# A GRU over 64 steps with an int8 output layer: two more groups of steps in the seven-product form, C12 ahead of C21, and the inverse scale spread by ScalarE

## The chip, the cores and the metric

The kernel runs on one core of one Trainium2 chip. The metric is the device time in microseconds (us) of one execution, the median of the runs shown. Engines are named as the profile names them: PE is TensorE's matmul, PEld its weight load, DVE is VectorE, ACT ScalarE, POOL GpSimd, SP SyncE, which here issues nearly all DMAs.

## The reference

A GRU cell runs over 64 time steps on 64 sequences, with 512 features; its hidden states go through an int8 layer with per-token scales, and the result is added to the input.

```python
def cell(h, x):
    gi = x @ W_ih + b_ih
    gh = h @ W_hh + b_hh
    i_r, i_z, i_n = jnp.split(gi, 3, axis=-1)
    h_r, h_z, h_n = jnp.split(gh, 3, axis=-1)
    r = jax.nn.sigmoid(i_r + h_r)
    z = jax.nn.sigmoid(i_z + h_z)
    n = jnp.tanh(i_n + r * h_n)
    h_new = (1.0 - z) * n + z * h
    return (h_new, h_new)
...
absmax = jnp.max(jnp.abs(x), axis=-1, keepdims=True)
scale = jnp.maximum(absmax, eps) / 127.0
q = jnp.clip(jnp.round(x / scale), -128, 127).astype(jnp.int8)
...
acc = jnp.einsum('bsk,nk->bsn', q, weight, preferred_element_type=jnp.int32)
out = acc.astype(jnp.float32) * in_scale * w_scale[:, 0] + bias
...
x = x + ffn(gru(cond_2048, x, ...))
```

## The kernel before

**Steps, pairs, trips.** A body of four steps, s = 0 to 3, is called a trip; there are 16 trips, t = 4 * trip + s. Trips 0 to 2 and the last two are written out, the others are a hardware loop. Two steps make a pair (128 rows: 64 sequences by 2 steps); pairs are numbered 0 to 31.

**A step.** PE multiplies hT by W_hh (`h_products`: ps_rz for the gates r and z, then ps_n). DVE adds gi to ps_rz (L817); ACT takes the sigmoid (`rz`); POOL makes `zh` = z * h and `omz` = 1 - z; DVE goes on with the gate n on ps_n (L823, L827, L835), ACT takes tanh, DVE multiplies by omz (L842) and adds zh (L845), which gives h. PE transposes h (L896, `transpose_h`), ACT copies the result to hT (L505), and the next step's `h_products` begin. While h is made, PE works on its fill (`wino_fill`), and between the transposition and the copy on one more product (`wino_rest`).

**The fill: gi = x @ W_ih, ahead of its use.** Each f32 operand is split in a high part and a rest (`x_hi` on ACT, `x_lo` on POOL; `wih_hi`, `wih_lo`), and one product of a 128-row chunk is three matmuls of 512 columns (hi*hi, lo*hi, hi*lo); "product" below counts these matmuls. The plain form needs 36 for a pair (`gi_matmuls`): 12 each for the two halves of the gates r and z and for n. From W_FIRST = 2 on, a trip makes gi of two pairs at once, 2 * trip + 2 and 2 * trip + 3: the gates r and z by seven block products in the place of eight (p1 to p7, 42 matmuls in the place of 48), and n plainly (`n1`, `n2`, 12 each). The block products need sums of the weights, made once (`make_t`: T1 to T4, 128x1024 each, in place in `wih`, split by ACT into `t_hi` and by POOL into `t_lo`), and sums of x for each trip (`make_s` on POOL: S3, S1, S2, S4, then `s_hi` on ACT, `s_lo` on POOL). In steps 0 to 7 POOL and ACT make these while PE does pairs 2 to 5 plainly.

DVE puts the blocks together (`wino_begin`): in step 2 p1_sum (`take_p1`) and u2, then u3; u2_step is POOL's; in step 0 of the next trip v, C21 (from p4 and u3) and C12 (from p3 and v), in step 1 C22, in step 3 C11. p3 comes ahead of p4 in PE's order. The bias sums that p1_sum and u2_step need (`add_tok_biases`, L383 to L386) are POOL's; their DMAs go into parts of `wih` that T3 leaves free.

**The output layer.** At the even steps DVE takes the reciprocal of a pair's scale (`invert`, L710), spreads it to 128 columns (`inv_wide`, L713), and PE transposes that one step later (L925). DVE quantizes in steps 0 and 2 (`quantize`, L750 to L759), PE multiplies by the int8 weights there (`ffn_products`, four matmuls), DVE scales in steps 1 and 3 (`scale_acc`), POOL adds the bias and x (`finish_y`). The int8 weights are cast once, by DVE behind step 1 (L849).

Every engine takes its instructions in the order written, and each dependence is a semaphore wait on the instruction.

Of the kernel before, what the change touches and what calls it, by code (L numbers as in the profile page):

```python
# [6 lines left out]
def gru_int8_kernel(nc, x_cols, x, cond, W_ih, W_hh, b_ih, b_hh, weight_t, w_scale, ffn_bias, out):  # L7
# [6 lines left out]
    B, T, D = x.shape  # L14
# [17 lines left out]
    with ctx:  # L32
# [40 lines left out]
        p1_sum = wih[:, 2, RZ:N0]  # L73
# [60 lines left out]
        warm_ready, x0_lo_ready = sem("warm_ready"), sem("x0_lo_ready")  # L134
        biases_ready, ffn_w_ready = sem("biases_ready"), sem("ffn_w_ready")
# [106 lines left out]
        def _(sp):  # L242
# [54 lines left out]
            load_x(2, 0)  # L297
            sp.dma_start(ffn_w8[:], weight_t.rearrange("(k p) n -> p k n", p=P)).then_inc(w8_loaded, 16)
# [55 lines left out]
        def _(pool):  # L354
# [21 lines left out]

            def split_t_lo(i, nth):
                pool.wait_ge(t_hi_ready, nth + 1)
                pool.tensor_tensor(t_lo[:, i], t_raw[i], t_hi[:, i].bitcast(F32), ALU.subtract).then_inc(t_lo_ready, 1)

            def add_tok_biases():
# [4 lines left out]
                pool.tensor_tensor(bias_step, bias_step, bias_first, ALU.subtract).then_inc(tok_biases_ready, 1)  # L386

# [18 lines left out]
            def wino_work(trip, s):  # L406
                nth = trip - W_FIRST
                if s == 0:
                    split_x_lo(2 * trip + 2, 0)
                    split_s_lo(S3, 4 * nth + 4)  # L410
                    split_s_lo(S2, 4 * nth + 4)
                elif s == 1:
                    split_x_lo(2 * trip + 3, 1)
                    split_s_lo(S1, 4 * nth + 4)
                elif s == 2:
                    split_s_lo(S4, 4 * nth + 4)
                    finish_y(pool, 2 * trip - 2, 0)
                else:
                    finish_y(pool, 2 * trip - 1, 1)
                    make_s(2 * trip + 4, nth + 1)  # L420

            def body(trip):
                for s in range(BODY):
# [3 lines left out]
                    if is_wino(trip) and s == 2:  # L427
                        pool.wait_ge(u2_ready, trip - W_FIRST + 1)
# [12 lines left out]
                    if trip < W_FIRST and s % 2 == 0:  # L441
                        split_x_lo(pair + 2, ps)
                    if s % 2 == 1:
                        finish_y(pool, pair - 2, ps)
                    if t == 0:
                        make_t(T3)
                    elif t == 1:
                        make_t(T1)
                    elif t == 2:
                        pool.wait_ge(t_ready, 2)  # L450
                        make_t(T2)
                    elif t == 3:
                        pool.wait_ge(t_ready, 3)
                        make_t(T4)
                        split_t_lo(T3, 0)
                    elif t == 4:
                        split_t_lo(T1, 1)
                    elif t == 5:
                        split_t_lo(T2, 2)
                    elif t == 6:  # L460
                        split_t_lo(T4, 3)
                        add_tok_biases()
                    elif t == 7:
                        pool.wait_ge(t_lo_ready, 4)
                        make_s(PLAIN, 0)
# [17 lines left out]
        def _(act):  # L483
# [24 lines left out]
            for piece in range(3 * K):  # L508
# [7 lines left out]
                if piece == 8:  # L516
                    split_x_hi(1, 1)
            copy_hT(0, 0)

            def body(trip):  # L520
                for s in range(BODY):
                    t = BODY * trip + s
                    pair = 2 * trip + s // 2
                    if is_wino(trip) or trip == W_LAST + 1:
                        if s < 2:
                            split_x_hi(2 * trip + 2 + s, s, trip - W_FIRST)
                        if s == 0 and is_wino(trip):
                            for i, count in ((S3, 1), (S1, 2), (S2, 3), (S4, 4)):
                                act.wait_ge(s_ready, 4 * (trip - W_FIRST) + count)
                                act.activation(s_hi[:, i], s_raw[i], ACT.Copy).then_inc(s_hi_ready, 1)  # L530
# [7 lines left out]
                    act.activation(gate, gate, ACT.Tanh).then_inc(n_ready, 1)  # L538

# [15 lines left out]
                    if isinstance(trip, int) and trip < W_FIRST:  # L555
                        if s % 2 == 0 and t > 0:
                            split_x_hi(pair + 2, s // 2)
                        if 1 <= t <= 4:
                            act.wait_ge(t_ready, t)
                            act.activation(t_hi[:, (T3, T1, T2, T4)[t - 1]], t_raw[(T3, T1, T2, T4)[t - 1]], ACT.Copy  # L560
                                           ).then_inc(t_hi_ready, 1)
# [4 lines left out]
        def _(dve):  # L566
            dve.memset(warm[:], 1.0).then_inc(warm_ready, 1)
            dve.memset(ones[:], 1.0)
# [94 lines left out]

            def wino_begin(trip, s):

                nth = trip - W_FIRST
                if s == 0:
                    if after_wino(trip):
                        make_v(nth - 1)
                        take_c21(nth - 1)  # L670
                        take_c12(nth - 1)
                    else:
                        take_gi(PLAIN - 1, 1, 0)
                    quantize(2 * trip - 2, 0, BODY * trip)
# [588 lines left out]
```

## Time and profile before

| | |
|---|---|
| median of 3 runs | 669.77 us (669.64 to 670.34) |
| profiled execution | 671.89 us, its span 668.6 us |
| mean granted TensorE clock | 0.999 |
| PE, DVE, POOL, ACT busy | 652.4, 518.6, 295.9, 137.2 us |

The span runs from the first to the last instruction of the profiled execution; its own time holds what lies around the span as well. All times of rows are counted from the span's start. The end of a matmul is modelled, so two in a row overlap in the rows; their starts tell the pace.

### The profile page before, as it was taken

What the parts mean: (1) busy time and instruction counts of PE and PEld (TensorE: products, weight loads), DVE (VectorE), ACT (ScalarE), POOL (GpSimd) and SP (SyncE); (2) the same over time, 40 slices, a digit from 0 to 9 for tenths busy, and PEclk for the clock granted to TensorE, in tenths of its full rate; (3) what the DMA queues carried; (4) which work ended last, traced back from release to release, by engine and by line L of the source; (5) the groups of instructions that cost most, each with busy time, mean ns of one, the idle gap of its engine ahead of it and who ended that gap; (6) DMA issues with size and microseconds to landing.
All of it is one profiled execution on the core that took longest, in us unless ns stands there. A gap on an engine that the chain in (4) does not pass through costs nothing.

```text
span 668.6 us, 10535 instructions
## 1 busy us (share of the span) xinstructions
PE 652.4 (98%) x3435; PEld 366.0 (55%) x3466; DVE 518.6 (78%) x1126; ACT 137.2 (21%) x295; POOL 295.9 (44%) x353
## 2 busy tenths in 40 slices
PE   7999999999999999999999999999999999999996
PEld 4655655655645555555655645555555655645543
DVE  6666767788787887888788787887888788786776
ACT  5212212121121212112121121212112121111111
POOL 1325646544544635435544544635435544533224
PEclk9999999999999999999999999999999999999999
DMA  8801221020111102011021111102011020121111
GB/s 278 280 1 45 70 60 49 17 64 32 32 47 43 38 29 55 32 39 47 16 63 31 31 47 45 37 28 55 31 39 47 16 63 31 31 64 32 31 33 48
DMA packets 21427, 34.72 MB, mean 52 GB/s; under 512 B 3232, under 2 KB 6688, under 8 KB 21408
## 3 DMA queue, kind: packets, MB, share of 16 engines
q1 hardware_dynamic: 21248, 34.29, 17.4%
q8 instruction: 10, 0.16, 0.1%
q10 hardware_dynamic: 160, 0.20, 0.1%
q14 instruction: 9, 0.07, 0.0%
HBM read 26.08 MB, written 8.39 MB: 52 GB/s over the span
## 4 chain that ended last, share of the span: by engine, by line
PE 78%; DVE 13%; issue 5%; POOL 1%; DMA 1%; SPq 1%; ACT 0%; DVEq 0%; POOLq 0%; ACTq 0%
PE ps_rz L909 27%; PE ps_gi_rz L1012 17%; PE ps_n L916 13%; PE ps_gi_rz L888 4%; DVE gi L608 4%; PE ps_gi_n L1012 3%; PE ps_hT L896 3%; PE ps_gi_d L1012 2%; PE ps_gi_n L888 2%; PE ps_ffn L933 2%; DVE scaled L750 1%; DVE ps_rz L817 1%; PE ps_hT L925 1%; DMA wih<-W_ih 1%; DVE h L845 1%
## 5 line engine op out<-in xcount | busy, mean ns | idle before, releaser
L909 PE MATMUL ps_rz<-whh,hT 128*64 128x512 f32 x1024 | 233.8, 598 | 0.0
L433 POOL TENSOR_TENSOR zh<-rz,h 128x256 f32<-128x256 f32 x64 | 46.9, 732 | 316.2 <-ACT rz L532 316.2
L909 PEld LDWEIGHTS ps_rz<-whh,hT 128*64 128x64 f32 x1024 | 67.7, 136 | 133.2 <-issue 110.4
L916 PE MATMUL ps_n<-whh,hT 128*64 128x256 f32 x1024 | 121.4, 379 | 0.0
L916 PEld LDWEIGHTS ps_n<-whh,hT 128*64 128x64 f32 x1024 | 73.5, 137 | 64.3 <-issue 36.6
L532 ACT ACTIVATE rz<-ps_rz 128x512 f32<-128x512 f32 x64 | 38.2, 597 | 267.9 <-DVE ps_rz L817 267.9
L817 DVE TENSOR_TENSOR ps_rz<-ps_rz,gi 128x512 f32<-128x512 f32 x64 | 44.6, 696 | 45.3 <-PE ps_rz L909 45.3
L608 DVE TENSOR_TENSOR gi<-ps_gi_rz,wih 64x512 f32<-64x512 f32 x72 | 49.5, 688 | 14.4 <-PE ps_gi_rz L1012 13.1
L505 ACT ACTIVATE hT<-ps_hT 128x256 f32<-128x256 f32 x64 | 24.6, 384 | 131.6 <-PE ps_hT L896 131.6
L364 POOL TENSOR_TENSOR x_lo<-x_raw,x_hi 128x512 fp32r<-128x512 f32 x31 | 40.0, 1290 | 23.7 <-ACT x_hi L494 23.7
L538 ACT ACTIVATE ps_n<-ps_n 128x256 f32<-128x256 f32 x64 | 23.6, 368 | 107.5 <-DVE ps_n L835 107.5
L1012 PE MATMUL ps_gi_rz<-wih_hi,x_hi 128*128 128x512 f32 x96 | 43.0, 448 | 0.0
L842 DVE TENSOR_TENSOR ps_n<-ps_n,omz 128x256 f32<-128x256 f32 x64 | 27.4, 427 | 16.2 <-ACT ps_n L538 13.9
L232 POOL TENSOR_TENSOR ffn<-acc_scaled,fbias_row 128x512 f16<-128x512 f32 x30 | 38.8, 1295 | 0.0
L1012 PE MATMUL ps_gi_rz<-wih_lo,x_hi 128*128 128x512 f32 x96 | 37.9, 395 | 0.0
L823 DVE TENSOR_TENSOR ps_n<-ps_n,bias_hh 128x256 f32<-128x256 f32 x64 | 27.7, 433 | 13.0 <-PE ps_n L916 12.1
L1012 PE MATMUL ps_gi_rz<-wih_hi,x_lo 128*128 128x512 f32 x96 | 37.5, 390 | 0.0
L236 POOL TENSOR_TENSOR y_tok<-x_tok,ffn 128x512 f32<-128x512 f32 x30 | 34.9, 1165 | 4.0 <-POOL ffn L232 2.5
L601 DVE TENSOR_TENSOR gi<-ps_gi_rz,bias_rzn 64x256 f32<-64x256 f32 x48 | 20.2, 422 | 20.9 <-PE ps_gi_rz L1012 20.4
L404 POOL TENSOR_TENSOR s_lo<-wih,s_hi 128x256 fp32r<-128x256 f32 x48 | 34.8, 736 | 0.0
L933 PE MATMUL ps_ffn<-ffn_w,q 128*128 128x512 bf16 x93 | 25.1, 379 | 4.8 <-issue 4.8
L827 DVE TENSOR_TENSOR ps_n<-ps_n,rz 128x256 f32<-128x256 f32 x64 | 27.7, 432 | 2.2
(164 smaller groups left out, 1105.5 us busy)
## 6 DMA issues: line engine op xcount, KB each, us to landing
x_raw<-x_cols SPq DMA_DIRECT2D x31, 256.0 KB, 2.6
x_tok<-x SPq DMA_DIRECT2D x62, 128.0 KB, 2.6
out<-y_tok SPq DMA_DIRECT2D x61, 128.0 KB, 2.3
wih<-W_ih SPq DMA_DIRECT2D x12, 256.0 KB, 5.8
whh<-W_hh SPq DMA_DIRECT2D x4, 512.0 KB, 7.9
whh<-W_hh SPq DMA_DIRECT2D x4, 256.0 KB, 9.7
wih<-b_ih SPq DMA_DIRECT2D x2, 256.0 KB, 3.4
wih<-b_hh SPq DMA_DIRECT2D x2, 256.0 KB, 5.3
```

Of the source, the lines that this page charges most:

```text
L232: eng.tensor_tensor(ffn16[:], acc_scaled[:], fbias_row[:], ALU.add).then_inc(ffn16_ready, 1)
L236: eng.tensor_tensor(y_tok[:, s], x_tok[:, s], ffn16[:], ALU.add).then_inc(y_ready, 1)
L364: pool.tensor_tensor(x_lo[:, s], x_raw[:, s], x_hi[:, s].bitcast(F32), ALU.subtract).then_inc(x_lo_ready, 1)
L433: pool.tensor_tensor(zh[:], rz[:, HALF:RZ], h[:, s % 2], ALU.mult).then_inc(zh_ready, 1)
L532: act.activation(rz[:], ps_rz[:], ACT.Sigmoid).then_inc(rz_ready, 1)
L608: return dve.tensor_tensor(gi[rows, ps, t2, 0:RZ], bank_[tok], addend[tok], ALU.add)
L817: dve.tensor_tensor(ps_rz[:], ps_rz[:], gi[:, ps, t2, 0:RZ], ALU.add).then_inc(rz_pre_ready, 1)
L888: last = pe.matmul(gi_bank(p, i)[:], xs[:, ps, k], ws[:, k, cols], start=(k == 0 and part == 0), stop=(k == K - 1 and part == 2))
L909: last = pe.matmul(ps_rz[half * B:(half + 1) * B, :], hT[:, slot, 2 * j + kh], whh[:, k, half * RZ:(half + 1) * RZ], start=(i == 0), stop= ...
L916: last = pe.matmul(ps_n[half * B:(half + 1) * B, 0:HALF], hT[:, slot, 2 * j + kh], whh[:, k, N0 + half * HALF:N0 + (half + 1) * HALF], sta ...
L933: last = pe.matmul(ps_ffn[:], q[:, 2 * j + kh], ffn_w[:, k], start=(i == 0), stop=(i == K - 1))
L1012: last = pe.matmul(bank_[:], xs, ws, start=(first and part == 0), stop=(final and part == 2))
```

## The change

Trips 0 and 1 take the seven-product form as well (W_FIRST is gone, trips 0 to 13 have it; PLAIN = 2, so pairs 0 and 1 alone are done plainly; two trips are written out ahead of the loop, FILL = 2). For that, POOL makes T3, T1 and T2 in the prologue and T4 in step 2, ACT splits the first three ahead of step 0, and the rests t_lo become DVE's, one in each of steps 0 to 3. make_s of the first group, the token biases' DMAs and their sums move to steps 0 and 1. p1_sum gets a tile of its own, x of pair 3 is loaded in the prologue, and three products of pair 1's n leave the prologue for step 0. In step 2 PE does all of n1 ahead of p2, whose second half goes behind the transposition. In step 0 DVE takes C12 ahead of C21. The spread of the inverse scale moves from DVE to ACT, behind tanh. The core of the diff:

```diff
-    FILL = 3
-    W_FIRST, W_LAST = 2, TRIPS - 3
-    PLAIN = 2 * W_FIRST + 2
+    FILL = 2
+    W_LAST = TRIPS - 3
+    PLAIN = 2
...
-        p1_sum = wih[:, 2, RZ:N0]
+        p1_sum = sb("p1_sum", [P, RZ])[:]
...
             load_x(2, 0)
+            load_x(3, 1)
...
-                if isinstance(trip, int) and trip == 1:
+                if isinstance(trip, int) and trip == 0:
                     sp.wait_ge(t_lo_ready, 1)
...
+            split_x_lo(1, 1)
+            pool.wait_ge(wih_lo_ready, 3 * K)
+            make_t(T3)
+            pool.wait_ge(biases_loaded, 64)
+            pool.tensor_tensor(bias_rzn[:, 0:RZ], bias_rzn[:, 0:RZ], bias_hh[:, 0:RZ], ALU.add
+                               ).then_inc(biases_ready, 1)
+            make_t(T1)
+            pool.wait_ge(t_ready, 2)
+            make_t(T2)
+            pool.wait_ge(h0_loaded, 32)
...
                     split_x_lo(2 * trip + 2, 0)
+                    if isinstance(trip, int) and trip == 0:
+                        make_s(PLAIN, 0)
...
                 elif s == 1:
+                    if isinstance(trip, int) and trip == 0:
+                        add_tok_biases()
                     split_x_lo(2 * trip + 3, 1)
...
             copy_hT(0, 0)
+            split_t_hi(T3, 1)
+            split_t_hi(T1, 2)
+            split_t_hi(T2, 3)
...
                     act.activation(gate, gate, ACT.Tanh).then_inc(n_ready, 1)
+                    if s % 2 == 0 and is_pair(pair - 1):
+                        if isinstance(trip, int) and pair == 1:
+                            act.wait_ge(ones_ready, 1)
+                        act.wait_ge(inv_ready, pair)
+                        wait(act, inv_cols_done, pair - 1)
+                        act.activation(inv_wide[:], ones[:], ACT.Copy, scale=inv[:]).then_inc(inv_wide_ready, 1)
...
+            def split_t_lo(i, count):
+
+                dve.wait_ge(t_hi_ready, count)
+                dve.tensor_tensor(t_lo[:, i], t_raw[i], t_hi[:, i].bitcast(F32), ALU.subtract).then_inc(t_lo_ready, 1)
...
-                        take_c21(nth - 1)
-                        take_c12(nth - 1)
+                        take_c12(trip - 1)
+                        take_c21(trip - 1)
...
                     dve.wait_ge(scale_ready, u + 1)
+                    wait(dve, inv_wide_ready, nth)
                     dve.reciprocal(inv[rows], scale[rows, ps]).then_inc(inv_ready, 1)
-                    dve.wait_ge(inv_ready, nth + 1)
-                    wait(dve, inv_cols_done, nth)
-                    dve.tensor_scalar(inv_wide[rows], ones[rows], inv[rows], None, ALU.mult
-                                      ).then_inc(inv_wide_ready, 1)
...
                     ffn_products(2 * trip - 1)
-                    for c in range(2):
-                        p2(trip, c)
-                    for c in range(K - 1):
+                    for c in range(K):
                         n1(trip, c)
+                    p2(trip, 0)
...
-            gi_matmuls(1, 1, 2, range(1))
```

VectorE from h of step 1 to the ps_rz add of step 2, first before the change:

```order
L845 TENSOR_TENSOR h<-ps_n,zh 128x256 [waits zh_ready,omz_n_ready]
L849 CAST ffn_w<-ffn_w 128x2048 [waits w8_loaded]
L592 TENSOR_TENSOR gi<-ps_gi_rz,bias_rzn 64x512 [waits gi_done0]
L592 TENSOR_TENSOR gi<-ps_gi_rz,bias_rzn 64x512
L817 TENSOR_TENSOR ps_rz<-ps_rz,gi 128x512 [waits gi_used1,gi_used0,rz_done]
```

The same place with the change (`wih` as an output is u2 at L647 and u3 at L653):

```order
L850 TENSOR_TENSOR h<-ps_n,zh 128x256 [waits zh_ready,omz_n_ready]
L854 CAST ffn_w<-ffn_w8 128x2048 [waits w8_loaded]
L641 TENSOR_TENSOR p1_sum<-ps_gi_rz0,wih 128x512 [waits tok_biases_ready,p1_done]
L647 TENSOR_TENSOR wih<-ps_gi_rz1,p1_sum 128x512 [waits p1_sum_ready,p6_done]
L653 TENSOR_TENSOR wih<-ps_gi_d,wih 128x512 [waits u2_step_ready,p7_done]
L664 TENSOR_TENSOR t_lo<-wih,t_hi 128x1024 [waits t_hi_ready]
L822 TENSOR_TENSOR ps_rz<-ps_rz,gi 128x512 [waits gi_used1,gi_used0,rz_done]
```

Between the cast and the ps_rz add there now stand four operations, two of which wait for POOL.

GpSimd from step 0 to step 2 before the change (L375 makes a T):

```order
L433 TENSOR_TENSOR zh<-rz,h 128x256 [waits rz_ready,h0_loaded]
L434 TENSOR_SCALAR omz<-rz 128x256
L364 TENSOR_TENSOR x_lo<-x_raw,x_hi 128x512 [waits x_hi_ready]
L375 TENSOR_TENSOR wih<-wih 128x2x512
L433 TENSOR_TENSOR zh<-rz,h 128x256 [waits rz_ready,h_ready]
L434 TENSOR_SCALAR omz<-rz 128x256
L375 TENSOR_TENSOR wih<-wih 128x2x512
L433 TENSOR_TENSOR zh<-rz,h 128x256 [waits rz_ready,h_ready]
```

With the change, from the end of step 0 on (L404 is s_lo, L372 to L375 are the token biases' sums, L436 is u2_step):

```order
L404 TENSOR_TENSOR s_lo<-wih,s_hi 128x256 [waits s_hi_ready] x2
L439 TENSOR_TENSOR zh<-rz,h 128x256 [waits rz_ready,h_ready]
L440 TENSOR_SCALAR omz<-rz 128x256
L372 TENSOR_TENSOR wih<-wih 128x512 [waits tok_biases_loaded]
L373 TENSOR_TENSOR wih<-wih 128x512
L375 TENSOR_TENSOR wih<-wih 128x512 [waits tok_bias_sums]
L363 TENSOR_TENSOR x_lo<-x_raw,x_hi 128x512 [waits x_hi_ready]
L404 TENSOR_TENSOR s_lo<-wih,s_hi 128x256 [waits s_hi_ready]
L436 TENSOR_TENSOR wih<-wih 128x512 [waits tok_biases_ready,u2_ready]
L439 TENSOR_TENSOR zh<-rz,h 128x256 [waits rz_ready,h_ready]
```

Six operations now stand between omz of step 1 and zh of step 2, where one stood.

VectorE at the start of step 0 inside the loop, before the change (ps_gi_rz0 holds p4, ps_gi_rz1 holds p3):

```order
L662 TENSOR_TENSOR wih<-ps_gi_n,wih 128x512 [waits u2_step_ready,p5_done]
L608 TENSOR_TENSOR gi<-ps_gi_rz0,wih 64x512 [waits u3_ready,p4_done]
L608 TENSOR_TENSOR gi<-ps_gi_rz0,wih 64x512
L608 TENSOR_TENSOR gi<-ps_gi_rz1,wih 64x512 [waits v_ready,p3_done]
L608 TENSOR_TENSOR gi<-ps_gi_rz1,wih 64x512
```

And with the change:

```order
L659 TENSOR_TENSOR wih<-ps_gi_n,wih 128x512 [waits u2_step_ready,p5_done]
L605 TENSOR_TENSOR gi<-ps_gi_rz1,wih 64x512 [waits v_ready,p3_done]
L605 TENSOR_TENSOR gi<-ps_gi_rz1,wih 64x512
L605 TENSOR_TENSOR gi<-ps_gi_rz0,wih 64x512 [waits u3_ready,p4_done]
L605 TENSOR_TENSOR gi<-ps_gi_rz0,wih 64x512
```

The wait for p4, the later product, moved behind the two adds that need p3.

## Rows read from the trace of the kernel before

**Rows 1.** The page, its parts 1 (busy us) and 4 (chain).
```profile
PE 652.4 (98%) x3435; PEld 366.0 (55%) x3466; DVE 518.6 (78%) x1126; ACT 137.2 (21%) x295; POOL 295.9 (44%) x353
...
PE 78%; DVE 13%; issue 5%; POOL 1%; DMA 1%; SPq 1%; ACT 0%; DVEq 0%; POOLq 0%; ACTq 0%
```

**Rows 2.** Chain in order of time, last prologue products: start, us, what.
```profile
22.89 0.68 PE ps_gi_n L888 x3
```

**Rows 3.** Windows cut at step starts: window, length, busy us (x instructions) per engine.
```profile
core 0: us, PE busy (x) PEld busy (x) DVE busy (x) ACT busy (x) POOL busy (x), PEclk, DMA share, GB/s
...
104.28:114.26 9.98, 9.82 (x54) 5.50 (x54) 7.24 (x16) 3.17 (x8) 6.59 (x9) 1.00 0.28 79
114.26:123.51 9.25, 9.25 (x51) 5.11 (x50) 7.21 (x17) 1.72 (x4) 3.07 (x4) 1.00 0.07 22
123.51:134.16 10.65, 10.49 (x57) 6.08 (x57) 7.77 (x17) 1.35 (x3) 5.50 (x6) 1.00 0.02 8
...
144.06:154.37 10.31, 9.99 (x53) 5.43 (x53) 9.74 (x22) 3.36 (x9) 5.72 (x8) 1.00 0.24 68
```

**Rows 4.** Waits of PE: us in total, times, longest.
```profile
PE ps_hT L896 <- DVE h L845: 2.3, 13, 0.3
```

**Rows 5.** Timeline, steps 12 and 13: start, us, what [idle before <-releaser].
```profile
144.17 2.81 DVE L608 TENSOR_TENSOR gi<-ps_gi_rz,wih 64x512 f32<-64x512 f32 x4 [1.30 <-PE ps_gi_rz L1012]
...
148.61 0.69 DVE L817 TENSOR_TENSOR ps_rz<-ps_rz,gi 128x512 f32<-128x512 f32 x1
...
151.08 1.28 POOL L364 TENSOR_TENSOR x_lo<-x_raw,x_hi 128x512 fp32r<-128x512 f32 x1
...
151.48 0.37 ACT L538 ACTIVATE ps_n<-ps_n 128x256 f32<-128x256 f32 x1 [1.55 <-DVE ps_n L835]
...
151.68 0.77 DVE L713 TENSOR_SCALAR inv_wide<-ones,inv 128x128 f32<-128x128 f32 x1
...
152.37 0.42 DVE L842 TENSOR_TENSOR ps_n<-ps_n,omz 128x256 f32<-128x256 f32 x1
...
153.31 0.44 PE L896 MATMUL ps_hT<-ident,h 128*128 128x128 f32 x2 [0.16 <-DVE h L845]
...
153.78 0.38 ACT L505 ACTIVATE hT<-ps_hT 128x256 f32<-128x256 f32 x1 [1.93 <-PE ps_hT L896]
...
158.08 0.70 DVE L817 TENSOR_TENSOR ps_rz<-ps_rz,gi 128x512 f32<-128x512 f32 x1 [0.96 <-PE ps_rz L909]
...
161.20 0.37 ACT L538 ACTIVATE ps_n<-ps_n 128x256 f32<-128x256 f32 x1 [1.79 <-DVE ps_n L835]
...
161.60 0.43 DVE L842 TENSOR_TENSOR ps_n<-ps_n,omz 128x256 f32<-128x256 f32 x1 [0.43 <-ACT ps_n L538]
```

**Rows 6.** Timeline of POOL, prologue to step 8.
```profile
18.72 1.29 POOL L369 TENSOR_TENSOR bias_rzn<-bias_rzn,bias_hh 128x512 f32<-128x512 f32 x1 [3.80 <-DMA bias_hh<-b_hh]
...
39.21 2.40 POOL L375 TENSOR_TENSOR wih<-wih 128x1024 f32<-128x1024 f32 x1
...
96.51 1.28 POOL L383 TENSOR_TENSOR wih<-wih 128x512 f32<-128x512 f32 x1
...
103.92 0.73 POOL L394 TENSOR_TENSOR wih<-x_raw 128x256 f32<-128x256 f32 x1
104.62 0.97 POOL L395 TENSOR_TENSOR wih<-x_raw 128x256 f32<-128x256 f32 x1
```

**Rows 7.** Timeline of DVE in the prologue, beside POOL's x_lo (13.63 to 14.92).
```profile
13.05 0.69 DVE L577 TENSOR_TENSOR wih_lo<-wih,wih_hi 128x512 fp32r<-128x512 f32 x1 [0.66 <-ACT wih_hi L515]
14.10 1.37 DVE L577 TENSOR_TENSOR wih_lo<-wih,wih_hi 128x512 fp32r<-128x512 f32 x1 [0.35 <-ACT wih_hi L515]
```

**Rows 8.** Timeline of DVE, first gi adds to the cast.
```profile
20.04 1.73 DVE L592 TENSOR_TENSOR gi<-ps_gi_n,bias_rzn 64x256 f32<-64x256 f32 x4 [3.38 <-POOL bias_rzn L369]
...
24.64 1.39 DVE L592 TENSOR_TENSOR gi<-ps_ffn,bias_rzn 64x512 f32<-64x512 f32 x2
...
41.01 1.68 DVE L849 CAST ffn_w<-ffn_w 128x2048 bf16<-128x2048 int8 x1
```

**Rows 9.** Tile inv_wide: duration in ns, shortest/middle/longest; first and last start.
```profile
L713 DVE TENSOR_SCALAR inv_wide<-ones,inv x31: 285/777/1283, 49.2 to 649.0; 128x128 f32<-128x128 f32 x31
```

More of the change, by code:

```diff
@@ L517, in _, with split_t_hi, split_s_hi @@
                     split_x_hi(1, 1)
+            def split_t_hi(i, count):
+                act.wait_ge(t_ready, count)
+                act.activation(t_hi[:, i], t_raw[i], ACT.Copy).then_inc(t_hi_ready, 1)
+            def split_s_hi(nth):
+                for i, count in ((S3, 1), (S1, 2), (S2, 3), (S4, 4)):
+                    act.wait_ge(s_ready, 4 * nth + count)
+                    act.activation(s_hi[:, i], s_raw[i], ACT.Copy).then_inc(s_hi_ready, 1)
             copy_hT(0, 0)
+            split_t_hi(T3, 1)
+            split_t_hi(T1, 2)
+            split_t_hi(T2, 3)
             def body(trip):
@@ L523, in body @@
                     pair = 2 * trip + s // 2
[L524 to L530, printed above, removed]
+                    if s < 2 and not is_step(t, 0) and (is_wino(trip) or trip == W_LAST + 1):
+                        split_x_hi(2 * trip + 2 + s, s, trip)
+                    if s == 0 and not is_step(t, 0) and is_wino(trip):
+                        split_s_hi(trip)
                     act.wait_ge(rz_pre_ready, t + 1)
                     act.activation(rz[:], ps_rz[:], ACT.Sigmoid).then_inc(rz_ready, 1)
-                    if isinstance(t, int) and t == 0:
+                    if is_step(t, 0):
                         split_x_hi(2, 0)
@@ L554, in body @@
                     copy_hT(t + 1, (s + 1) % RING)
[L555 to L561, printed above, removed]
+                    if is_step(t, 0):
+                        split_s_hi(0)
+                    elif is_step(t, 2):
+                        split_t_hi(T4, 4)
             steps(act, body)
@@ L1067, in p4 @@
                 if c == 0:
-                    pe.wait_ge(c11_taken, trip - W_FIRST + 1)
+                    pe.wait_ge(c11_taken, trip + 1)
                     pe.wait_ge(x_lo_ready, 2 * trip + 3)
+                    if not after_wino(trip):
+                        pe.wait_ge(t_lo_ready, 4)
                 last = by_t(ps_gi[0], x_hi[:, 1, 2 + c], x_lo[:, 1, 2 + c], T4, c, c == 0, c == 1)
@@ L1076, in p5 @@
                 if c == 0:
-                    pe.wait_ge(n2_taken, trip - W_FIRST + 1)
-                    pe.wait_ge(s_lo_ready, 4 * (trip - W_FIRST) + 3)
+                    pe.wait_ge(n2_taken, trip + 1)
+                    pe.wait_ge(s_lo_ready, 4 * trip + 3)
+                    if not after_wino(trip):
+                        pe.wait_ge(t_lo_ready, 3)
                 last = by_t(ps_gi[2], s_hi[:, S1, c], s_lo[:, S1, c], T1, c, c == 0, c == 1)
@@ L1143, in wino_rest @@
                 elif s == 2:
-                    n1(trip, K - 1)
+                    p2(trip, 1)
                 else:
@@ L1214, in body @@
                         gi_matmuls(LAST - 1, 0, 0, range(1))
-                    elif isinstance(t, int) and t == 0:
-                        gi_matmuls(2, 0, 0, range(1, 2))
-                    elif isinstance(t, int) and t > T - 8:
+                    else:
                         later_fill(t)
-                    elif t2 == 0:
-                        gi_matmuls(pair + 1, 1 - ps, 2, range(K - 1, K))
-                    else:
-                        gi_matmuls(pair + 2, ps, 1, range(K - 2, K if t == BODY * W_FIRST - 1 else K - 1))
             steps(pe, body)
```

135 lines of the change are left out of this document (48 added, 87 removed).

## The prediction, made before the changed kernel ran

> **What bounds the kernel now.** I read the page's busy shares and its chain first. TensorE (PE) is busy 98% of the span and holds 78% of the chain that ended last, VectorE (DVE) 13% [rows 1]. Work taken from PE therefore shortens the span, and where DVE stands in the chain PE waits for it.
>
> The second view cuts the span into steps. A step's PE work is the 16 + 16 recurrent passes, the products that fill the wait for h, and the transposition of h. A product of 512 columns costs 0.68 / 3 = 0.227 us [rows 2]. The step from 114.26 has 15 such products and lasts 9.25 us; the one from 104.28 also has the four products of the output layer, 9.98; the one from 123.51 has 18 and the output layer, 10.65, as 9.98 + 3 x 0.227 would have it [rows 3]. These steps are full. The one from 144.06 does what that from 104.28 does and lasts 10.31: 0.33 us of waiting [rows 3]. It is step 0 of a group whose seven products came from the group before (all but the first such group).
>
> The waits of PE name the cause: 13 waits of the transposition for h [rows 4], which are the twelve step 0s of trips 3 to 14 and one at 102.5. (Their 2.3 us understate it, since the row counts PE busy to a modelled end; the step lengths give 0.33 each.)
>
> The third view is the timeline of such a step [rows 5]. After p4 ends, at 144.17, DVE adds c21 and c12 (2.81 us), then quantizes, and only at 148.61 adds to ps_rz; in the next step that add comes 3.71 us after the step's start (158.08 against 154.37), here 4.55. Then inv_wide (151.68, 0.77 us) lies on DVE between the last add ahead of tanh and the product with omz: tanh ends at 151.85, the product starts at 152.37; without inv_wide it starts 0.40 after tanh's start (161.20, 161.60), so 0.49 earlier. PE transposes at 153.31 instead of 152.98.
>
> **The change, part by part.**
>
> *Two more groups in the seven-product form.* The products in steps 0 to 7 and the prologue, counted from the loops, fall from 141 + 3 to 132: three leave the prologue (step 0 starts 0.68 earlier than 23.5, at 22.8) [rows 2]. Full steps of the first group, which has no output layer in steps 0 and 2, would be 9.25, 9.25, 9.93 and 9.93 (18 products: 9.25 + 3 x 0.227); of the second 9.98, 9.25, 10.65 and 9.93. Their sum is 78.2; step 8 would start at 101.0 instead of 104.28. That is -3.3 us, in which the wait at 102.5 (GpSimd, POOL, late with its biases) is gone too.
>
> *What the first group must now wait for.* The preparation moves forward in time.
> Step 0: POOL makes T3 (2.4 us for 1024 columns, [rows 6]) as soon as the weights are split, at 16.8 (two splits of 0.69 behind the one from 14.10, [rows 7]), so its bias sum starts at 19.2 instead of 18.72, and DVE at 20.5 instead of 20.04. DVE's sets of gi adds end 6.0 us later (24.64 + 1.39 - 20.04) [rows 8], at 26.5. New behind them is t_lo(T3), two SBUF inputs, 1024 columns. Its price isn't in the trace: 0.42 us for 256 columns [rows 5] and 0.69 for 512 [rows 7] give 1.23 by the slope; the ends are 0.69 and POOL's 2.4 for the same columns. I take 1.23, as both DVE rows are the engine's own. The ps_rz add comes at 27.7, against 22.8 + 3.7 = 26.5 otherwise. From there to h the operations of [rows 5] make 3.6 us (0.7 add, 0.6 sigmoid, five products of 0.43 with their gaps, 0.4 tanh): h at 31.3. PE, which transposes 1.0 before a full step's end (153.31, 154.37), could do so at 22.8 + 9.25 - 1.0 = 31.05. The wait is 0.3 us.
> Step 1 starts at 32.3. t_lo(T2) ends at about 35.8, ahead of the ps_rz add at 36.05: free.
> Step 2: POOL's sum of the token biases follows omz of step 1. POOL's next work stands 2.5 behind a ps_rz add (148.61, 151.08), so it starts at 38.6; three sums of 1.29 make 3.9 us [rows 6]. DVE's cast of ffn_w falls into them, at 40.4. In the old trace it took 1.68 us from 41.01, with a POOL sum running until 39.21 + 2.40 = 41.61, so alone 1.08 [rows 6, 8]. A waiting DVE operation runs as soon as POOL's running one ends (inv_wide ended at 152.45, POOL's x_lo at 152.36), so the third sum is held by up to 1.08. The bounds are 0 and 1.08; POOL's row of 0.97 instead of 0.73 at 104.62 [rows 6] shows that it can be held; as the cast is first in line, I take 1.08. The biases are then ready at 43.5. Behind them DVE makes p1_sum and u2 (0.79 + 0.69), to 45.0; POOL makes x_lo and s_lo (1.28, 0.73), then u2_step (1.27), to 46.7; DVE makes u3 (0.69) and t_lo(T1) (1.23), to 48.7, and only then the ps_rz add, whose due time is 41.6 + 3.7 = 45.3. From a late add to h are 4.16 us (148.61 to 153.24, less 0.49 that leaves with inv_wide): h at 52.9. PE could transpose at 41.6 + 9.93 - 1.0 = 50.5. The wait is 2.4 us.
> Step 3: t_lo(T4) ends at 57.3, the due add is at 57.6: free. Together the first group loses 2.7 (0 if all is covered; 4.1 more if DVE pays 2.4 for each of the four t_lo).
>
> The Trainium skill, page "SBUF — State Buffer", section "SBUF: two separate sides", calls this a lock of one port pair that VectorE and GpSimd share, held for a whole instruction, which also takes in VectorE operations with two SBUF inputs. The trace agrees: a wih_lo split took 1.37 us instead of 0.69 beside POOL's x_lo [rows 7]. By the page the held sum loses the whole 1.08, as in my sum; by POOL's one row of +0.24 it would come to 664.4.
>
> *C12 in front of C21.* p3 ends before p4, and DVE sat idle 1.30 us ahead of c21 [rows 5]. c12's 1.4 us go into that idle time, so c21 and all behind it come some 1.3 earlier; the ps_rz add is then bound by PE at 3.71. h gains 0.84.
>
> *inv_wide on ScalarE (ACT).* 31 operations leave DVE, of 0.29 us at the shortest and 0.78 in the middle [rows 9]; h gains another 0.49 in step 0. Step 2 gains likewise on DVE, but PE is full there. ACT's price isn't shown: below a 128x256 copy (0.38). It lies after tanh, in ACT's idle 1.93 us ahead of the copy of hT [rows 5]: nothing on the path; if that cover were gone, 31 x 0.38.
> Either edit alone covers the 0.33, so the two are worth 12 x 0.33 = 4.0 us, not their sum.
> By the Trainium skill, page "ScalarE: Activation LUTs", section "Rules for kernel authors", a multiplication belongs on VectorE, which is faster per element. The rows say so only for an undisturbed VectorE (0.29); beside POOL it takes 0.77 and more. By the rule this edit would gain nothing, and the sum would stay, as c12 covers the wait.
>
> *n1 ahead of p2 in step 2; p1_sum in its own tile; x(3) loaded early.* The same products on PE. n1 needs u2, p2 only p1_sum; in later groups DVE makes u2 while PE is still in the recurrent passes, so nothing is lost. DVE's adds of n1 no longer wait for the step's last product; that add wasn't what PE waited for. I cost all three at nothing.
>
> **Sum.** -3.3 + 2.7 - 4.0 = -4.6 us. The profiled execution took 671.89 us, 3.3 more than its span of 668.6; with the change it would take 667.3. The median of the runs, 669.77, lies 2.1 below it, and what is saved is saved in both: 665.2 us.
>
> **Rivals.**
> A. As above: 665.2, range of its own 664.0 to 666.4. Chance 0.66.
> B. The first group waits longer (t_lo at POOL's price, or a longer queue on POOL): for it speaks that every wait there hangs on POOL, in order; against it, that DVE's rows scale with columns. Up to 4.1 more: 666.4 to 669.3. Chance 0.15.
> C. The first group's waits are covered (no held sum, no late add), by up to all of its 2.7: 662.5 to 664.0. Chance 0.08.
> D. Step 0 of the later groups goes on waiting, because quantize, moved 1.3 us forward, now runs beside POOL's four S sums and is held. Against it: h would be 0.84 + 0.49 - 0.33 = 1.0 ahead of PE's need. Then only -3.3 + 2.7 = -0.6 is left: 669.2. Chance 0.07.
> E. Slower: inv_wide in ACT's row ahead of the copy of hT, for which PE waits at every step's start. If ACT's operation took over 1.9 us beyond tanh, all 31 even steps would grow. To end above 669.77 + 1.3 it must cost 1.9 + 5.9 / 31 = 2.1 us; at 2.15 the time is 665.2 + 31 x 0.25 = 672.9. ACT's row of 0.38 for twice the columns speaks against it. Chance 0.04.
>
> A measurement of this kernel tells 0.2% (1.3 us) from no change. A, C and nearly all of B are faster by more: 0.88; D and a tail of B the same: 0.08; E slower: 0.04. The range holds A, C's inner half and most of B: 663.0 to 667.6, about 8 in 10.
>
> **What would show each step right or wrong.** Right: step 0 at 22.8; two waits of the transposition for h in the first group, 0.3 in step 0 and 2.4 in step 2, the latter behind the token biases on POOL; step 8 at 103.7; from there on step 0 at 9.98 and trips at 39.8 us; inv_wide on ACT under 0.4 us. I am wrong if PE waits for t_lo, s_lo or x_lo in its fill in step 1, if the cast doesn't hold POOL, if any later step 0 still lasts 10.3, or if the copy of hT comes later after its transposition.

## The result, and the profile after

The changed kernel took 664.11 us, the median of six runs (663.53 to 665.63), beside 670.24 for the kernel before (six runs, 669.64 to 670.43): a ratio of 0.9914 (0.9902 to 0.9927), 6.1 us. Six more runs, beside other runs of before, had a median of 665.47 (663.82 to 667.00): 0.9924 (0.9908 to 0.9939), 4.8 us. The forecast was 665.2, 4.6 under the 669.77 that was known then. The profiled run took 663.70 us, with a span of 661.8; the span before was 668.6.

The page's busy shares and chain:

```profile
PE 647.1 (98%) x3423; PEld 365.4 (55%) x3454; DVE 507.4 (77%) x1107; ACT 150.1 (23%) x334; POOL 301.5 (46%) x367
...
PE 91%; DVE 3%; POOL 2%; issue 1%; DMA 1%; SPq 1%; ACT 1%; DVEq 0%; POOLq 0%
```

PE is busy for 98% of the span as before, 5.3 us less in all, and its part of the chain rose from 78% to 91% while DVE's fell from 13% to 3% [rows 1]: but for step 2, PE waits for DVE almost nowhere now. The windows, cut where the steps start (steps 0 to 3, then 8 and 12):

```profile
22.09:31.68 9.59, 9.47 (x51) 5.08 (x50) 8.60 (x15) 5.49 (x8) 5.73 (x6) 1.00 0.93 318
31.68:40.91 9.23, 9.23 (x50) 5.03 (x50) 7.78 (x16) 3.25 (x8) 7.81 (x10) 1.00 0.17 62
40.91:52.94 12.03, 10.11 (x53) 5.60 (x52) 8.53 (x18) 1.66 (x4) 8.72 (x8) 1.00 0.22 67
52.94:62.86 9.92, 9.92 (x54) 5.75 (x53) 8.31 (x17) 2.61 (x5) 2.76 (x5) 1.00 0.00 0
102.59:112.52 9.93, 9.77 (x53) 5.51 (x53) 7.77 (x19) 3.55 (x10) 5.48 (x8) 1.00 0.28 79
...
142.31:152.25 9.94, 9.78 (x54) 5.52 (x54) 7.87 (x19) 3.70 (x10) 5.48 (x8) 1.00 0.31 79
```

Step 12, which lasted 10.31 us [rows 3], lasts 9.94. Step 2 lasts 12.03: the one long wait that is left, which the waits of PE name too, in place of the 13 waits of [rows 4]:

```profile
PE ps_hT L901 <- DVE h L850: 1.9, 1, 1.9
```

The timeline of that wait, POOL and DVE:

```profile
39.17 1.28 POOL L373 TENSOR_TENSOR wih<-wih 128x512 f32<-128x512 f32 x1
...
39.71 1.82 DVE L854 CAST ffn_w<-ffn_w 128x2048 bf16<-128x2048 int8 x1
40.53 2.13 POOL L375 TENSOR_TENSOR wih<-wih 128x512 f32<-128x512 f32 x1
42.62 1.28 POOL L363 TENSOR_TENSOR x_lo<-x_raw,x_hi 128x512 fp32r<-128x512 f32 x1
42.77 0.69 DVE L641 TENSOR_TENSOR p_sum<-ps_gi_rz,wih 128x512 f32<-128x512 f32 x1 [1.24 <-POOL wih L375]
43.57 0.69 DVE L647 TENSOR_TENSOR wih<-ps_gi_rz,p_sum 128x512 f32<-128x512 f32 x1
43.86 0.73 POOL L404 TENSOR_TENSOR s_lo<-wih,s_hi 128x256 fp32r<-128x256 f32 x1
...
44.55 1.27 POOL L436 TENSOR_TENSOR wih<-wih 128x512 f32<-128x512 f32 x1
45.92 0.69 DVE L653 TENSOR_TENSOR wih<-ps_gi_d,wih 128x512 f32<-128x512 f32 x1 [1.66 <-POOL wih L436]
46.53 1.21 DVE L664 TENSOR_TENSOR t_lo<-wih,t_hi 128x1024 fp32r<-128x1024 f32 x1
47.66 0.69 DVE L822 TENSOR_TENSOR ps_rz<-ps_rz,gi 128x512 f32<-128x512 f32 x1
```

This is the chain of the forecast, link by link: the third token-bias sum (L375) beside the cast, p1_sum and u2 behind it on DVE, x_lo, s_lo and u2_step on POOL, u3, t_lo(T1), and only then the add to ps_rz. PE's last product ahead of the transposition started 2.31 us before it, where 0.23 is usual: a wait of 2.08.

Step 12, which answers to [rows 5]:

```profile
146.02 0.70 DVE L822 TENSOR_TENSOR ps_rz<-ps_rz,gi 128x512 f32<-128x512 f32 x1 [0.18 <-PE ps_rz L914]
...
149.14 0.37 ACT L532 ACTIVATE ps_n<-ps_n 128x256 f32<-128x256 f32 x1 [1.80 <-DVE ps_n L840]
149.42 0.40 ACT L538 ACTIVATE inv_wide<-ones,inv 128x128 f32<-128x128 f32 x1
...
149.54 0.43 DVE L847 TENSOR_TENSOR ps_n<-ps_n,omz 128x256 f32<-128x256 f32 x1 [0.24 <-ACT ps_n L532]
150.01 0.42 DVE L850 TENSOR_TENSOR h<-ps_n,zh 128x256 f32<-128x256 f32 x1
...
151.72 0.38 ACT L488 ACTIVATE hT<-ps_hT 128x256 f32<-128x256 f32 x1 [1.90 <-PE ps_hT L901]
```

The add waits for PE alone, 3.71 us after the step's start; the product with omz follows tanh's start by 0.40; inv_wide takes 0.40 in ACT's idle time, and 1.90 of it is left.

### The profile page after: what moved, and what is told of

The parts are those of the page before. It is cut to its first block, busy times and chain, and to the rows that moved or that the text cites. A ratio compares the mean times of both kernels' runs of the same rounds, so it can differ in the third digit from the quotient of the medians.

```text
span 661.8 us, 10610 instructions
## 1 busy us (share of the span) xinstructions
PE 647.1 (98%) x3423; PEld 365.4 (55%) x3454; DVE 507.4 (77%) x1107; ACT 150.1 (23%) x334; POOL 301.5 (46%) x367
## 4 chain that ended last, share of the span: by engine, by line
PE 91%; DVE 3%; POOL 2%; issue 1%; DMA 1%; SPq 1%; ACT 1%; DVEq 0%; POOLq 0%
PE ps_rz L914 34%; PE ps_gi_rz L1017 20%; PE ps_n L921 16%; PE ps_gi_n L1017 9%; PE ps_ffn L938 4%; PE ps_gi_d L1017 3%; PE ps_hT L901 2%; PE ps_gi_rz L893 2%; PE ps_hT L930 1%; DMA wih<-W_ih 1%; PE ps_gi_n L893 1%; PE ps_gi_rz L945 1%; DVE gi L589 1%; SPq L278 1%; DVE wih_lo L574 0%
## 5 line engine op out<-in xcount | busy, mean ns | idle before, releaser
L1017 PE MATMUL ps_gi_rz<-wih_hi,x_hi 128*128 128x512 f32 x112 | 49.9, 446 | 0.0
L1017 PE MATMUL ps_gi_rz<-wih_lo,x_hi 128*128 128x512 f32 x112 | 44.0, 393 | 0.0
L1017 PE MATMUL ps_gi_rz<-wih_hi,x_lo 128*128 128x512 f32 x112 | 43.9, 392 | 0.0
L404 POOL TENSOR_TENSOR s_lo<-wih,s_hi 128x256 fp32r<-128x256 f32 x56 | 41.2, 745 | 0.5 <-ACT s_hi L510 0.5
L605 DVE TENSOR_TENSOR gi<-ps_gi_rz,wih 64x512 f32<-64x512 f32 x56 | 38.6, 689 | 2.3
L598 DVE TENSOR_TENSOR gi<-ps_gi_n,bias_rzn 64x256 f32<-64x256 f32 x60 | 25.3, 422 | 14.7 <-PE ps_gi_n L1017 14.1
L598 DVE TENSOR_TENSOR gi<-ps_gi_rz,bias_rzn 64x256 f32<-64x256 f32 x56 | 23.6, 422 | 13.6 <-PE ps_gi_rz L1017 13.1
```

The lines of the kernel that those rows point to most:

```text
L404: pool.tensor_tensor(s_lo[:, i], s_raw[i], s_hi[:, i].bitcast(F32), ALU.subtract).then_inc(s_lo_ready, 1)
L598: last = dve.tensor_tensor(gi[rows, ps, t2, RZ:], bank_[t2 * B:(t2 + 1) * B, half * HALF:(half + 1) * HALF], bias_rzn[rows, RZ:], ALU.add)
L605: return dve.tensor_tensor(gi[rows, ps, t2, 0:RZ], bank_[tok], addend[tok], ALU.add)
L1017: last = pe.matmul(bank_[:], xs, ws, start=(first and part == 0), stop=(final and part == 2))
```

## Experiments

**Which of the two later edits removes the waits.** Three kernels are the changed one with C21 first, with inv_wide on DVE, with both; the fourth is the kernel before with the two edits alone.

```
-  take_c12(trip - 1)            -  act.activation(inv_wide[:], ones[:], ACT.Copy, scale=inv[:])
   take_c21(trip - 1)            +  dve.tensor_scalar(inv_wide[rows], ones[rows], inv[rows], None, ALU.mult)
+  take_c12(trip - 1)
```

> The changed kernel with C21 taken ahead of C12 again; inv_wide stays on ScalarE. My theory, either edit alone covers step 0's wait: the ps_rz add falls back from 0.64 to about 1.5 us behind the last rz product in step 0, h ends 0.84 later, and as it ended 0.8 ahead of the transposition, step 0 of trips 3 to 14 stays within 9.93 to 9.98 us; time 664.1, at most 0.5 more. Rival, C12 in front is what removes the wait: step 0 at 10.3, 12 x 0.38 = 4.6 us more, 668.7.

> The changed kernel with inv_wide on VectorE again; C12 stays in front of C21. My theory: C12 in front alone covers the wait too. The add stays at 0.64 behind the last rz product, h ends up to 0.5 later, step 0 stays at 9.93 to 9.98. In the first group, step 2 waits for h anyway and grows by inv_wide's stretch there, 0.3 to 0.5. Time 664.1 + 0.4 = 664.5. Rival, inv_wide on ScalarE is what removes the wait: 12 x 0.38 more, 668.7 to 669.

> The changed kernel with both undone, C21 first and inv_wide on VectorE: what is left is the seven-product form from the first group and its preparation. My theory: step 0 of trips 3 to 14 is back at 10.31, 12 x 0.38 = 4.6 us and 0.4 in step 2 of the first group and 0.4 in the late step 0: 669.5, so only 0.7 under the kernel before, as -3.3 + 2.7 has it. Rival, that the first group gives more than 0.6 by itself and the two edits less: under 668.

> The kernel before with only C12 in front of C21 and inv_wide on ScalarE. By the waits in the traces: 12 x 0.38 in step 0 of trips 3 to 14, 0.44 in the step 0 behind them and 0.2 in step 62, so 5.2 us under the kernel before, 665.2, and 1.1 over the changed kernel. Rival, by the terms of my prediction: 12 x 0.33 = 4.0 under it, 666.4.

Measured: C21 first 664.90 us (0.9922, 0.9908 to 0.9936), inv_wide on DVE 664.52 (0.9911, 0.9897 to 0.9924), both 671.35 (1.0008, 0.9999 to 1.0017), the kernel before with the two edits 665.23 (0.9924, 0.9912 to 0.9937). Windows of step 12 in these four, in this order:

```profile
142.29:152.22 9.93, 9.77 (x53) 5.51 (x53) 8.76 (x20) 3.70 (x10) 5.49 (x8) 1.00 0.22 56
```
```profile
144.24:154.17 9.93, 9.77 (x53) 5.50 (x54) 8.46 (x20) 3.39 (x9) 5.47 (x8) 1.00 0.28 79
```
```profile
144.98:155.29 10.31, 9.99 (x54) 5.43 (x54) 9.75 (x22) 3.40 (x9) 5.47 (x8) 1.00 0.26 64
```
```profile
143.47:153.40 9.93, 9.93 (x54) 5.50 (x53) 7.78 (x19) 3.67 (x10) 5.72 (x8) 1.00 0.29 83
```

Either edit alone holds step 0 at 9.93; without both it is back at 10.31. With C21 first DVE runs its adds behind p4 and comes to ps_rz 4.54 us after the step's start instead of 3.71, yet PE loses nothing:

```profile
142.39 2.82 DVE L605 TENSOR_TENSOR gi<-ps_gi_rz,wih 64x512 f32<-64x512 f32 x4 [1.20 <-PE ps_gi_rz L1017]
...
146.83 0.69 DVE L822 TENSOR_TENSOR ps_rz<-ps_rz,gi 128x512 f32<-128x512 f32 x1
...
150.57 0.42 DVE L850 TENSOR_TENSOR h<-ps_n,zh 128x256 f32<-128x256 f32 x1
```

h ends at 150.99, and PE's transposition in that profile starts at 151.21, behind its products. The kernel before with the two edits is 5.0 us faster in the medians (4.2 to 5.9 by the interval of its ratio). In its profile step 0 of trips 3 to 13 is 0.38 shorter and that of trip 14 0.44, 4.6 together, and 4.6 is what it gains from step 8 to the end; so not 4.0, but not the 5.2 that I had written either: I had counted the step of trip 14 twice, and step 62 lasts 9.19 with the edits as without. With both undone I had written 669.5; I had forgotten that the second and third group (steps 4 and 8) then wait as well (10.37 and 10.31 us), and that a clock may fall (below). Its result says that the seven-product form in the first two groups, as it is prepared here, gives by itself nothing that this measurement sees.

**What the first group waits for.** One suspect at a time, then together.

```
cast_on_act    -  dve.tensor_copy(ffn_w, ffn_w8 as I8)        # step 1, behind h
               +  act.activation(ffn_w, ffn_w8 as I8, Copy)   # step 1, behind copy_hT
t1_behind_h    -  split_t_lo(T1, 2)   # step 2, behind make_u3
               +  split_t_lo(T1, 2)   # step 2, behind h
all_four       both, and
               take_p1:  -  wait tok_biases_ready 1    +  wait tok_bias_sums 1
               bias_rzn + bias_hh:  -  pool, behind make_t(T3)    +  dve
t1_in_step3    all_four, but split_t_lo(T1, 2) in step 3, ahead of split_t_lo(T4, 4)
```

> The changed kernel with the cast of ffn_w on ScalarE behind the copy of hT in step 1, instead of on VectorE. My theory: the cast holds POOL's third token-bias sum (2.13 us instead of 1.29). Without it that sum takes 1.29, the biases come 0.84 earlier, and all behind them: step 2 of the first group falls from 12.03 to 11.2, time 663.3. Rival, the sum is late or long for another reason, or something else in the row (x_lo, s_lo, u2_step) takes the place: step 2 stays at 12.0, time 664.1.

> The changed kernel with t_lo(T1) made at the end of step 2, behind h, instead of ahead of the ps_rz add. My theory: t_lo(T1) stands in the chain behind the token biases, so without it the add of step 2 comes 1.2 us earlier, step 2 of the first group lasts 10.8 instead of 12.03, and step 3 takes the operation into its slack (h there ended 0.8 ahead of the transposition). Runs at 662.5; and if it is the long wait of PE that brings the clock to half in step 3 in some runs, none lies 1.5 or more above the lowest. Rival, the add waits for something else in that row: step 2 stays at 12.0, runs at 663.5 to 666 as before.

> The changed kernel with four things moved: the cast of ffn_w on ScalarE, t_lo(T1) behind h of step 2, p1_sum waiting for the first token-bias sum alone, and the first bias sum on VectorE instead of behind T3 on GpSimd. My theory of what the first group waits for: each of its two waits (0.28 in step 0, 2.08 in step 2) hangs on these and goes; step 0 at 9.3, step 2 at 9.95, no run with the clock at half: 663.7 - 2.4 = 661.3. Rival, another one takes their place (x_lo, s_lo and u2_step, which follow on GpSimd): step 2 still at 10.5 or more, 662 or above.

> The kernel with four things moved, but t_lo(T1) now in step 3, behind the adds of n1 and c11, instead of right behind h of step 2, where it took 2.64 us (1.22 elsewhere), beside T4 on GpSimd. My theory: GpSimd's T4 held it, and that wait, not the operation itself, made step 3 wait 1.0 us. Behind T4 it takes 1.2, the add of step 3 is 0.6 late, which the 0.8 of slack ahead of the transposition covers: step 3 at 9.95, steps 0 to 7 in 78.2 us, 1.0 under the kernel with four things moved, 662.1. Rival, step 3 has no room for 1.2 us of any kind: it stays at 10.4 or more, 662.6 or above.

Measured: the cast on ScalarE 663.70 us (0.9896, 0.9881 to 0.9911), t_lo(T1) behind h 664.17 (0.9902, 0.9887 to 0.9917), all four moved 663.13 (0.9895, 0.9879 to 0.9911), t_lo(T1) in step 3 662.71 (0.9893, 0.9879 to 0.9907). All lie 0.4 to 1.8 above what I had written; the steps tell more.

With the cast on ScalarE the third sum takes 1.28 us instead of 2.13:

```profile
40.94 1.28 POOL L375 TENSOR_TENSOR wih<-wih 128x512 f32<-128x512 f32 x1
```

So the cast held it, by 0.85. Step 2 fell from 12.03 to 11.38, 0.65 and not 0.85; p1_sum there started 0.52 after the sum's end instead of 0.11, and why is open. It made u2 late, for which u2_step on POOL now waited 0.15 us; that is most of the 0.2 that is missing.

With t_lo(T1) behind h, step 2 fell to 10.88 (forecast 10.8), but step 3 rose by 1.0, with a new wait of 0.9 for h there: no gain. The kernel with all four moved shows the same, step 2 at 10.03 and step 3 at 10.94, and why:

```profile
49.24 2.39 POOL L368 TENSOR_TENSOR wih<-wih 128x1024 f32<-128x1024 f32 x1
```
```profile
50.08 2.64 DVE L669 TENSOR_TENSOR t_lo<-wih,t_hi 128x1024 fp32r<-128x1024 f32 x1
```

POOL's T4 runs to 51.63; t_lo(T1), which takes 1.22 by itself, ends 1.09 behind that, and DVE's adds of step 3 all come late. Put behind T4, the same operation costs nothing:

```profile
52.73 2.36 DVE L669 TENSOR_TENSOR t_lo<-wih,t_hi 128x1024 fp32r<-128x1024 f32 x2
55.12 0.70 DVE L826 TENSOR_TENSOR ps_rz<-ps_rz,gi 128x512 f32<-128x512 f32 x1
```

Two of them take 2.36, step 3 lasts 9.92, and the windows of steps 0 to 7 add up to

```profile
sum 78.18, PE 78.18 PEld 43.85 DVE 61.58 ACT 22.44 POOL 42.40; mean PE 9.77 PEld 5.48 DVE 7.70 ACT 2.81 POOL 5.30
```

against 80.49 in the changed kernel. By the modelled ends PE is busy through all of it; its transposition in step 2 still waits 0.12. So the four moves together take away what the first group waited for. For step 0, which lasts 9.24 instead of 9.58, it is the bias sum, the only one of the four that stands ahead of that wait; what the move of p1_sum's wait is worth by itself wasn't tried. The median of this version is 7.5 us under the kernel before and 2.8 under the changed kernel, measured beside it.

**The clock behind the long wait.** In the profiles of the kernels with inv_wide on DVE and with both edits undone, step 3 lasted 11.05 and 11.63 us instead of 9.92. Two kernels change what PE does in the wait of step 2: one fills it with eight products that nobody reads, one makes it 1.2 us longer.

```
warm_in_wait   +  for _ in range(8): pe.matmul(ps_ffn, warm[:, 0:P], warm)   # step 2, ahead of transpose_h
fifth_t_lo     +  dve.tensor_tensor(t_lo[T4], t_raw[T1], t_hi[T1], subtract)   # step 2, ahead of the ps_rz add
```

> The changed kernel with eight products of 512 columns (1.8 us) whose result nobody reads, put into step 2 of the first group where PE waits 2.08 us for h. Theory: in some runs that wait brings the granted clock to half in step 3 (11.05 and 11.63 us instead of 9.92 in two profiles), which is why runs of the changed kernel lie at 663.5 to 664.3 and at 665.2 to 665.6. With PE busy the clock stays at 1.0, step 2 is no longer than 12.1, and all five runs lie at 663.5 to 664.4. Rival, the clock falls for a reason that has nothing to do with PE's idle time: the runs spread to 665.5 as before.

> The changed kernel with one more operation like t_lo (1.2 us on VectorE, its result written over later) ahead of the ps_rz add of step 2: PE's wait there grows from 2.08 to 3.3 us. If the wait is what brings the clock down, it now falls in nearly every run: step 2 at 13.2, step 3 at 11 to 11.6, all runs at 666.2 to 666.9. Rival, the clock falls now and then whatever the wait: runs at 664.9, with some at 666.5 as before.

> A second profile of the changed kernel, and times beside the kernels of this call. Step 2 again waits about 2.1 us. Theory, such a wait sometimes brings the clock to half at the start of step 3: step 3 at 9.9 or at 11.0 to 11.6, and runs spread over 663.5 to 666. Rival, the clock fell in two profiles because of what those kernels did otherwise: step 3 at 9.9 and no spread beyond that of the kernel before.

Measured: the wait filled 664.49 (663.96 to 665.04; 0.9907, 0.9892 to 0.9922), the longer wait 667.01 (665.69 to 668.17; 0.9943, 0.9929 to 0.9956), and the changed kernel again 665.47. Both forecasts of the spread were too narrow: two of four filled runs lie above 664.4, and the runs with the longer wait lie on both sides of 666.2 to 666.9. The changed kernel's second profile (a run of 666.26 us) has the same wait of 2.06, and then:

```profile
41.42:53.50 12.08, 10.17 (x53) 5.60 (x52) 8.58 (x18) 1.66 (x4) 8.77 (x8) 0.99 0.20 66
53.50:57.00 3.50, 3.50 (x11) 1.15 (x12) 3.04 (x5) 1.06 (x1) 0.25 (x1) 0.54 0.00 0
57.00:60.50 3.50, 3.50 (x28) 1.52 (x22) 1.37 (x4) 0.60 (x1) 0.24 (x1) 1.00 0.00 0
```

The third figure from the end is the granted clock: 0.54 in the first 3.5 us of step 3, so nearly all of it at 1.2 GHz, with 11 products where the first profile has 19 at 1.00:

```profile
52.94:56.44 3.50, 3.50 (x19) 1.21 (x20) 3.10 (x5) 1.06 (x1) 0.31 (x1) 1.00 0.00 0
```

Step 3 lasts 11.48 instead of 9.92. With the wait at 3.2 us the profile shows the same fall, 0.55:

```profile
55.48:59.00 3.52, 3.52 (x11) 1.15 (x12) 3.03 (x4) 1.06 (x1) 0.20 (x1) 0.55 0.00 0
```

and with the wait filled it shows none:

```profile
54.03:57.50 3.47, 3.47 (x17) 1.20 (x18) 3.11 (x5) 1.06 (x1) 0.32 (x1) 1.00 0.00 0
```

So PE's idle time ahead of step 3 is what precedes the fall: of six profiles with an unfilled wait of 2.06 us or more, four show it (step 3 is 1.1 to 1.7 us longer); of the five whose waits there are 1.4 or less, or filled, none. The longest wait gave a median 1.5 to 2.9 above the changed kernel's, 1.2 of it the wait itself.

The runs without a profile have one figure that bears on it, the mean granted clock of the whole span. In the eleven profiles just named it is 0.996 or 0.997 where the clock fell in step 3, and 0.998 to 1.000 where it didn't. Of the changed kernel's twelve runs five are at 0.995 to 0.997, and these take 665.23 to 667.00 us; the seven at 0.998 or more take 663.53 to 664.78. Of all runs with the unfilled wait 22 of 38 are at 0.997 or less, of those with the wait filled or shortened 2 of 21, of the kernel before 1 of 35. A mean doesn't say where the clock fell, so this counts likely falls, and is not shown for each run. If it holds, the changed kernel's median depends on how many of its runs had one: two of the first six, three of the later six.

**Where step 0 starts.** The first profile after starts step 0 at 22.09, the one before at 23.50: 1.4 us, twice the 0.68 of the three products.

> A second profile of the kernel before. Step 0 started at 23.50 in its first profile and at 21.99 to 23.31 in eight profiles of kernels that share the changed kernel's first microseconds. If the three products that leave the stretch ahead of step 0 are worth 0.68, step 0 starts at 22.7 to 24.0 here. If where it starts is mostly the spread of the loads, anywhere from 22 to 24.

It started at 22.52 (span 667.6, 669.55 us). The kernel before with the two edits, whose prologue is that of before, started at 22.90; the nine profiles with the changed prologue at 21.99 to 23.31, middle 22.39. The spread of the start, 1.3 us, is wider than the term; the middles differ by 0.5, which fits 0.68 but doesn't show it.

## Why the prediction was right

Rival A came in: the time lies in the range, 1.1 below the forecast in the first six runs, 0.3 above in the later six. That it came so near is in part luck. The seven runs in which the clock seems to have held have a median of 663.88, 6.4 under the 670.24 of before and just outside A's own range; the other five, 666.15, are slowed by what no term of the sum foresaw, the fall of the clock. Of the 1.8 by which 6.4 exceeds the forecast, the terms below give 0.9; the rest is open, and the start of step 0 alone varies by more than that. By its terms:

- **Two more groups, -3.3.** Right where it can be seen. The sum of full steps 0 to 7, forecast 78.2, measured 78.18 once the waits are gone but for 0.1. The 0.68 ahead of step 0 is lost in the spread of the start.
- **The first group's waits, +2.7.** The places, the chain and the order were right; the size was 0.28 and 2.08, together 2.4. t_lo on DVE took 1.21 to 1.23 as costed (ns, shortest, middle, longest):

```profile
L664 DVE TENSOR_TENSOR t_lo<-wih,t_hi x4: 1209/1218/1226, 25.6 to 54.9; 128x1024 fp32r<-128x1024 f32 x4
```

Of the 0.3 too much, 0.2 is the third sum, "held by up to 1.08": it was held by 0.85. Most of the rest lies between the biases and the ps_rz add, which took 5.00 (42.66 to 47.66) instead of 5.2. When the sum started, at 40.53, 1.00 of the cast was left, and it lost 0.85; t_lo in the kernel with four things moved started with 1.55 of T4 left and lost 1.42. By the Trainium skill, page "SBUF — State Buffer", section "SBUF: two separate sides", whichever of two such operations starts second waits for the whole of the other; the rows are 0.15 and 0.13 short of that.

- **The two edits, -4.0.** The mechanism was right, and that either alone suffices: shown by the kernels with one undone. The size was 12 x 0.38, from 10.31 to 9.93; I had taken 9.98, the step from 104.28, as the full one, and it is itself 0.05 longer than any step 0 inside the loop now. From step 8 to the end the changed kernel gained 5.1 and, in its second profile, 4.6; 0.3 of the difference is in eleven steps with s = 2, at 10.61 in the one profile and 10.64 in the other. The move to ScalarE gains no time of its own (664.52 with inv_wide on DVE), for the reason given, that C12 covers the wait. Per operation it was costed a little low, "below" 0.38; it takes 0.39 in every one of 31, and on VectorE, in the kernel with inv_wide there, 0.29 to 1.28 with 0.52 in the middle:

```profile
L538 ACT ACTIVATE inv_wide<-ones,inv x31: 392/395/397, 50.8 to 642.3; 128x128 f32<-128x128 f32 x31
```
```profile
L714 DVE TENSOR_SCALAR inv_wide<-ones,inv x31: 285/518/1284, 51.0 to 644.6; 128x128 f32<-128x128 f32 x31
```

By the Trainium skill, page "ScalarE: Activation LUTs", section "Rules for kernel authors", a multiplication belongs on VectorE, which is faster per element. The rows agree for the shortest, 0.29 against 0.39, and not for the middle.

- **A term that was missing.** After PE's wait in step 2 the clock can fall, and then the first two groups cost 82.1 us from step 0 to step 8 instead of 80.5 (80.8 before): the seven-product form loses there 1.3 us instead of gaining 0.3. The profiled one of the six later runs had it, the profiled one of the first six did not; by the mean clock five of the twelve did.
- **B, C, D, E.** PE waited for h nowhere in the first group beyond the two places forecast (B); they were not covered (C); step 0 of trips 1 to 14 lasts 9.93, though quantize now runs beside POOL's sums (D); hT's copy has 1.90 us of idle time ahead of it (E).
- **The signs.** Step 0 started at 22.09 and 22.60 (22.8 forecast), step 8 at 102.59 and 104.72 (103.7), the latter with the fall; trips last 39.70 to 39.73 (39.8). Step 1 is full at 9.23 and 9.25, so PE waited there for none of t_lo, s_lo and x_lo.

Taken together: the kernel before with the two edits alone (665.23) is in the median as fast as the changed kernel (664.11 and 665.47). The gain in the median is that of the order and of inv_wide, not of the seven-product form in two more groups. By the mean clocks that form is worth about 1.3 where the clock holds (663.88) and costs about 0.9 where it seems to fall (666.15); it pays clearly where its preparation is out of the way, 662.71.

## What to carry to other kernels

When work is saved on the engine that is always busy, follow what must be ready earlier for it: here nearly three quarters of what PE saved was waited away behind one queue, and a wait of 2 us on PE was in some executions followed by 1.1 to 1.7 us more at the lower clock. Two edits that shorten the same chain are worth the wait that they cover, once; undo each alone to see it. A VectorE operation with two SBUF inputs cost here nearly all that GpSimd's running operation had left besides its own time (2.64 us for 1.22, with 1.55 left), so place such a one by what GpSimd does then, not by how much idle time VectorE has.

## What the runs showed that was not expected

- The granted clock fell from 2.4 to 1.2 GHz at the start of step 3 in four of six profiles after PE had idled 2.06 to 3.2 us, and the 16 passes of the rz products then spread over 4.2 to 4.8 us instead of 3.06; the same wait left it at 1.00 in two profiles. By the mean clock of each run it probably fell in 22 of 38 runs with such a wait, in 2 of 21 with the wait filled or shortened.
- t_lo of 1024 columns took 1.22 us on VectorE, and 2.61 and 2.64 when it began 0.84 us after a GpSimd operation of 2.37 and 2.39 had begun: it ended 1.1 behind that one.
- The start of step 0 moved by 1.3 us between profiles of the same prologue, more than several of the terms that were argued about.
